# A Mamba-2 block with a ternary feed-forward net: y and x1 turned by DMA instead of on TensorE

## The edit

TensorE's transposes of y and x1 are gone, with their PSUM banks. ScalarE and VectorE now make the hi and lo f16 parts while tokens still lie on the partitions, from SBUF: y's in y16, which lies over the gate's buffer zs2, x1's in a new tile x16. The RMS scale is folded into that split. SyncE then issues DMA transposes: two per chunk for y, each of 128 partitions x 1024 f16 (hi and lo of 512 columns, 256 KB) with a semaphore of its own, and one of the same size for x1. yT has one buffer, so y's transposes of chunk c wait for the product with W_out of chunk c-1; that product moves behind y of chunk c. x1's norm and transpose move later too. The lags are another set (not shown in full), and the dummy matmuls at the start are fewer before the sums and more before the first tile's transposes of the convolution's output.

```diff
...
+        x16 = sb("x16", [P, 2, D], F16)
...
+        y16 = zs2[:, :, :].rearrange("p s n -> p (s n)").bitcast(F16).rearrange("p (s w i n) -> p s w i n", s=2, w=2, i=2)
...
-                if c:
-                    plan.append(("x1_norm", t, c - 1))
                 if ahead and c < 3:
                     plan.append(("u_scale", t + 1, c))
-                if last:
-                    spare(early)
-                plan.append(("y_chunk", t, c, 0))
+                plan += [("y_chunk", t, c, 0), ("y_chunk", t, c, 1), ("rms", t, c), ("rms_scale", t, c), ("turn_y", t, c)]
                 if c:
-                    plan.append(("turn_x1", t, c - 1))
-                plan += [("y_chunk", t, c, 1), ("rms", t, c), ("rms_scale", t, c)]
+                    plan.append(("project", t, c - 1))
+                    if c + 1 < NC:
+                        plan.append(("res", t, c + 1))
                 spare(filler, 2 if c >= NC - 2 else 1)
                 if last:
-                    spare(early, 2)
+                    spare(early, 3)
                 else:
                     plan += [("cb", t, c + 1), ("gate", t, c + 1, 0)]
                 if done is not None and f < NC:
                     plan.append(("ffn_last", done, f))
-                plan.append(("turn_y", t, c))
                 spare(filler)
                 if done is not None and f < NC:
                     plan.append(("ffn_store", done, f))
@@ -339,17 +337,15 @@
                     plan += [("gate", t, c + 1, 1), ("xdt", t, c + 1), ("xs", t, c + 1), ("decay", t, c + 1)]
                 else:
                     spare(early)
+                if c:
+                    plan += [("x1_norm", t, c - 1), ("turn_x1", t, c - 1)]
                 spare(filler)
                 if ahead and c == NC - 2:
                     plan.append(("u_split", t + 1))
-                plan.append(("project", t, c))
                 spare(filler)
-                if c + 2 < NC:
-                    plan.append(("res", t, c + 2))
-            spare(early)
-            plan.append(("x1_norm", t, NC - 1))
-            spare(early)
-            plan.append(("turn_x1", t, NC - 1))
+            plan.append(("project", t, NC - 1))
+            spare(early, 2)
+            plan += [("x1_norm", t, NC - 1), ("turn_x1", t, NC - 1)]
...
-        WARM = {'wsum': 12, 'tr': 0, 'y_state': 1, 'new_state': 0, 'y_chunk': 0, 'turn_y': 0, 'turn_x1': 2}
+        WARM = {'wsum': 1, 'tr': 9, 'y_state': 0, 'new_state': 0, 'y_chunk': 0, 'turn_y': 0, 'turn_x1': 3}
...
-            def turn_y(t, c):
-                k = NC * t + c
-                if t == 0:
-                    keep_warm(WARM["turn_y"], "yt", k, 0)
-                for w in range(2):
-                    pe.wait_ge(sem["y_norm"], k + 1)
-                    bank = take("yt", k, w)
-                    for x in range(XB):
-                        i = nc.tensor.transpose(bank[:, x * P:(x + 1) * P],
-                                                y[:, (XB * w + x) * P:(XB * w + x + 1) * P], ident[:, :])
-                    i.then_inc(sem["yt_full"], 1)
-
             def project_out(t, c):
                 k = NC * t + c
                 pe.wait_ge(sem["wout_lo"], XT)
                 bank = take("po", k)
                 for x in range(XT):
-                    pe.wait_ge(sem["yT_lo"], 2 * k + x // XB + 1)
+                    pe.wait_ge(sem[f"yT_in{x // XB}"], 16 * (k + 1))
                     for yi, wi in ((0, 0), (0, 1), (1, 0)):
-                        i = mm(bank[:, :], yT[:, yi * XT + x, :], Wout[:, wi, x, :],
+                        i = mm(bank[:, :], yT[:, (x // XB * 2 + yi) * XB + x % XB, :], Wout[:, wi, x, :],
                                start=(x == 0 and yi == wi), stop=(x == XT - 1 and yi == 1))
                 i.then_inc(sem["po_full"], 1)
 
-            def turn_x1(t, c):
-                k = NC * t + c
-                if t == 0:
-                    keep_warm(WARM["turn_x1"], "xt", k)
-                pe.wait_ge(sem["x1_norm"], k + 1)
-                bank = take("xt", k)
-                for kd in range(KD):
-                    i = nc.tensor.transpose(bank[:, kd * P:(kd + 1) * P], x1[:, c, kd * P:(kd + 1) * P], ident[:, :])
-                i.then_inc(sem["xt_full"], 1)
-
             def up(t, e):
                 pe.wait_ge(sem["ffn_ready"], 1)
-                pe.wait_ge(sem["x1T_lo"], NC * (t + 1))
+                pe.wait_ge(sem["x1T_in"], 16 * NC * (t + 1))
...
-                    ve.wait_ge(sem["yt_full"], 2 * k)
+                    ve.wait_ge(sem["y_lo"], 2 * k)
...
-                for w in range(2):
-                    hi, lo = (yT[:, i * XT + XB * w:i * XT + XB * w + XB, :].rearrange("p x n -> p (x n)")
-                              for i in range(2))
-                    ve.wait_ge(sem["yT_hi"], 2 * k + w + 1)
-                    ve.wait_ge(sem["po_full"], k)
-                    v.scalar_tensor_tensor(lo, bank_of["yt", k, w][:, :], NORM_GAIN, hi, ALU.mult,
-                                           ALU.subtract).then_inc(sem["yT_lo"], 1)
+                for w, cols in enumerate(halves):
+                    hi, lo = (y16[:, c % 2, w, i, :] for i in range(2))
+                    ve.wait_ge(sem["y_hi"], 2 * k + w + 1)
+                    v.scalar_tensor_tensor(lo, y[:, cols], st[:, t % 2, c, 1:2], hi, ALU.mult,
+                                           ALU.subtract).then_inc(sem["y_lo"], 1)
...
-                hi, lo = (x1T[:, i, :, c * P:(c + 1) * P] for i in range(2))
-                bv = bank_of["xt", k][:, :].rearrange("p (k n) -> p k n", k=KD)
-                ve.wait_ge(sem["x1T_hi"], k + 1)
-                v.scalar_tensor_tensor(lo, bv, NORM_GAIN, hi, ALU.mult, ALU.subtract).then_inc(sem["x1T_lo"], 1)
+                ve.wait_ge(sem["x1_hi"], k + 1)
+                v.scalar_tensor_tensor(x16[:, 1, :], x1[:, c, :], NORM_GAIN, x16[:, 0, :], ALU.mult,
+                                       ALU.subtract).then_inc(sem["x1_lo"], 1)
...
-                se.wait_ge(sem["y_gate"], 2 * (k - 2) + 2)
+                for half_in in ("yT_in0", "yT_in1"):
+                    se.wait_ge(sem[half_in], 16 * (k - 1))
...
-                act(yT[:, 0:XT, :].rearrange("p x n -> p (x n)"), y, ACT.Square,
+                act(y16[:, c % 2, 0, :, :].rearrange("p i n -> p (i n)"), y, ACT.Square,
                     accum_out=ss).then_inc(sem["y_ss"], 1)
 
             def rms_scale(t, c):
                 k = NC * t + c
                 se.wait_ge(sem["rms_r"], k + 1)
-                act(y, y, ACT.Copy, scale=st[:, t % 2, c, 1:2]).then_inc(sem["y_norm"], 1)
-
-            def turn_y(t, c):
-                k = NC * t + c
-                for w in range(2):
-                    hi = yT[:, XB * w:XB * w + XB, :].rearrange("p x n -> p (x n)")
-                    se.wait_ge(sem["yt_full"], 2 * k + w + 1)
-                    se.wait_ge(sem["y_ss"], k + 1)
-                    act(hi, bank_of["yt", k, w][:, :], ACT.Copy, scale=NORM_GAIN).then_inc(sem["yT_hi"], 1)
+                se.wait_ge(sem["y_ss"], k + 1)
+                for w, cols in enumerate(halves):
+                    act(y16[:, c % 2, w, 0, :], y[:, cols], ACT.Copy, scale=st[:, t % 2, c, 1:2]).then_inc(sem["y_hi"], 1)
...
-                se.wait_ge(sem["xt_full"], k + 1)
-                se.wait_ge(sem["gate_full"], ET * t)
-                se.wait_ge(sem["wout_lo"], XT)
-                act(x1T[:, 0, :, c * P:(c + 1) * P], bv, ACT.Copy, scale=NORM_GAIN).then_inc(sem["x1T_hi"], 1)
+                se.wait_ge(sem["x1_norm"], k + 1)
+                se.wait_ge(sem["x1T_in"], 16 * k)
+                act(x16[:, 0, :], x1[:, c, :], ACT.Copy, scale=NORM_GAIN).then_inc(sem["x1_hi"], 1)
...
-                then(g.tensor_scalar(r, ss, 1.0 / DI, RMS_EPS, ALU.mult, ALU.add))
+                then(g.tensor_scalar(r, ss, 1.0 / (DI * NORM_GAIN ** 2), RMS_EPS / NORM_GAIN ** 2, ALU.mult, ALU.add))
...
+            def turn_y(t, c):
+                k = NC * t + c
+                sy.wait_ge(sem["po_full"], k)
+                if c == 0:
+                    sy.wait_ge(sem["cs_done"], 2 * t + 2)
+                for w in range(2):
+                    sy.wait_ge(sem["y_lo"], 2 * k + w + 1)
+                    nc.sync.dma_start_transpose(
+                        yT[:, 2 * XB * w:2 * XB * (w + 1), :],
+                        y16[:, c % 2, w, :, :].rearrange("p i n -> p (i n)")).then_inc(
+                            sem[f"yT_in{w}"], 16)
+
+            def turn_x1(t, c):
+                k = NC * t + c
+                sy.wait_ge(sem["x1_lo"], k + 1)
+                sy.wait_ge(sem["gate_full"], ET * t)
+                sy.wait_ge(sem["wout_lo"], XT)
+                nc.sync.dma_start_transpose(
+                    x1T[:, :, :, c * P:(c + 1) * P].rearrange("p i k n -> p (i k) n"),
+                    x16[:, :, :].rearrange("p i n -> p (i n)")).then_inc(sem["x1T_in"], 16)
...
```

(63 more changed lines are left out.)

## The computation

```
x = u                                            # (4, 1024, 512) f32
zxbcdt = x @ W_in.T                              # z 1024, xBC 1280, dt 16
xBC = silu(causal_conv4(xBC) + conv_b)           # x 1024, B 128, C 128
dt  = softplus(dt + dt_bias);  dA = cumsum(dt * -exp(A_log)) per chunk
y   = y_diag + y_off + Dp * x                    # state space scan, 16 heads of 64
yg  = y * silu(z)
yg  = yg * rsqrt(mean(yg * yg, axis=-1) + EPS)   # RMS norm over 1024
x1  = layernorm(x + (yg * norm_w) @ W_out.T)     # W_out: 512 x 1024
hid = silu(x1 @ ternary(W_up).T) * (x1 @ ternary(W_gate).T)   # 2048
out = layernorm(x1 + hid @ ternary(W_down).T)
```

## Where the time went without the edit

| what | value |
|---|---|
| time, median of 3 | 1745.38 us (1744.13 to 1745.7) |
| profiled execution, its own time | 1743.44 us |
| its span, mean granted clock | 1742.2 us, 0.971 |
| PE busy | 1616.6 us (93%) |
| DVE, ACT, POOL busy | 1169.2 (67%), 734.3 (42%), 339.2 (19%) |
| chain that ended last, by engine | PE 67%, DVE 11%, ACT 7%, POOL 4%, issue 4% |
| DMA | 46.47 MB, mean 27 GB/s; the queue's share of the 16 engines 7.7% |

### Its profile

The page is one execution under the profiler, slowest core; times in us unless marked ns, Lnnn a source line. Parts: engine busy times, 40 slices in busy tenths (PEclk is TensorE's granted clock), DMA queues, the critical chain, the costliest instruction groups (busy, mean ns, idle before and its releaser), DMA issues.

```text
span 1742.2 us, 22244 instructions
## 1 busy us (share of the span) xinstructions
PE 1616.6 (93%) x8370; PEld 860.4 (49%) x8370; DVE 1169.2 (67%) x2051; ACT 734.3 (42%) x1159; POOL 339.2 (19%) x415
## 2 busy tenths in 40 slices
PE   5658899999999999999999999999999999999898
PEld 3445545555444554455444555455544554455443
DVE  6755757766856677577766768676775668656444
ACT  5765644335433454334533345334533345333322
POOL 1003400242001410143001420033100340024200
PEclk9769999999999999999999999999999999989899
DMA  7132100000000000001000000000000000000000
GB/s 255 38 121 79 55 1 1 20 25 31 1 14 18 19 25 1 14 19 43 1 14 7 25 31 1 14 19 19 25 1 13 25 13 1 14 1 25 13 0 24
DMA packets 26634, 46.47 MB, mean 27 GB/s; under 512 B 8608, under 2 KB 9120, under 8 KB 25504
## 3 DMA queue, kind: packets, MB, share of 16 engines
q1 hardware_dynamic: 26528, 45.06, 7.7%
HBM read 36.26 MB, written 8.39 MB: 26 GB/s over the span
## 4 chain that ended last, share of the span: by engine, by line
PE 67%; DVE 11%; ACT 7%; POOL 4%; issue 4%; DVEq 0%; ACTq 0%; POOLq 0%
PE psF L736 24%; PE psM L558 15%; PE psF L745 10%; PE psM L715 5%; PE psM L692 3%; PE psF L715 3%; POOL S L1445 2%; PE psM L611 1%; PE psM L704 1%; DVE st L1079 1%; DVE work L1026 1%; PE psF L660 1%; DVE x L1088 1%; ACT work L1251 1%; ACT work L1319 1%
## 5 line engine op out<-in xcount | busy, mean ns | idle before, releaser
L736 PE MATMUL psF<-x1T,Wup 128*128 128x512 f16 x1024 | 243.5, 381 | 3.9 <-DVE work L1108 2.5
L736 PE MATMUL psF<-x1T,Wgate 128*128 128x512 f16 x1024 | 241.9, 379 | 0.0
L558 PE MATMUL psM<-uTs,Win 128*128 128x512 f16 x960 | 222.8, 385 | 8.2 <-DVE Win L848 7.3
L745 PE MATMUL psF<-Wdown,hid 128*128 128x512 fp8e4 x1024 | 228.7, 379 | 0.4 <-DVE hid L1118 0.4
L558 PE MATMUL psM<-Win,uTs 128*128 128x512 f16 (+1 forms) x1152 | 198.9, 322 | 1.5 <-issue 1.4
L1118 DVE TENSOR_TENSOR hid<-work,hid 128x512 f16<-128x512 f32 x128 | 97.7, 764 | 143.4 <-ACT hid L1355 143.4
L957 DVE SCALAR_TENSOR_TENSOR work<-work,cw 128x512 f32<-128x512 f32 x240 | 179.8, 749 | 5.7
L1364 ACT ACTIVATE work<-psF,wsc 128x512 f32<-128x512 f32 x128 | 88.0, 688 | 222.5 <-PE psF L736 211.9
L1428 POOL TENSOR_TENSOR work<-xtok,dts 128x1024 f32<-128x1024 f32 x28 | 53.3, 1903 | 575.5 <-ACT xtok L1270 575.5
L736 PEld LDWEIGHTS psF<-x1T,Wgate 128*128 128x128 fp8e4 x1024 | 100.3, 98 | 121.0 <-issue 0.4
L736 PEld LDWEIGHTS psF<-x1T,Wup 128*128 128x128 fp8e4 x1024 | 99.9, 98 | 120.5 <-DVE work L1108 5.4
(11 more groups left out here) (208 smaller groups left out, 2270.4 us busy)
## 6 DMA issues: line engine op xcount, KB each, us to landing
uTf<-in_uT SPq DMA_DIRECT2D x8, 1024.0 KB, 5.5
res<-in_u SPq DMA_DIRECT2D x32, 256.0 KB, 2.7
out_y<-x SPq DMA_DIRECT2D x32, 256.0 KB, 2.0
hid<-in_W_inT SPq DMA_DIRECT2D x4, 512.0 KB, 8.4
work<-in_W_inT SPq DMA_DIRECT2D x1, 2048.0 KB, 9.5
hid<-in_W_upT SPq DMA_DIRECT2D x2, 1024.0 KB, 6.4
hid<-in_W_gateT SPq DMA_DIRECT2D x2, 1024.0 KB, 5.5
hid<-in_W_downT SPq DMA_DIRECT2D x2, 1024.0 KB, 5.4
```

The lines of the kernel that those rows point to most:

```text
L558: i = mm(bank, w if channels_out else x, x if channels_out else w, start=(kd == 0 and wi == ui), stop=(kd == KD - 1 and wi == 1))
L736: ins = mm(bank[:, :], Wm[:, kd, e * P:(e + 1) * P], x1T[:, i, kd, :], start=(kd == 0 and i == 0), stop=(kd == KD - 1 and i == 1))
L745: ins = mm(bank[:, :], hid[:, i, n, c * P:(c + 1) * P], Wdown[:, h * EH + n, :], start=(n == 0 and i == 0), stop=(n == EH - 1 and i == 1))
```

## Measured

The edit saved 2.4% of the run time.

The changed kernel takes 1704.12 us (median of 4, 1702.59 to 1704.75) against 1745.32 us: a ratio of 0.9764, 95% interval 0.9747 to 0.9781, or 41 us less. The forecast was 1700 us.

A forecast was written before the change was run, and what follows sets the result against it. TensorE, busy 193.5 of 200 us in a middle stretch, was taken to bound the kernel. The terms summed as 1745 - 43 - 25 + 14 + 10 = 1701 us, forecast as 1700 us, range 1658 to 1780.

The forecast's parts named there:

- 43 us of its work leave the path: TensorE's transposes of y and x1 go: 28 us for y and 15 us for x1, by their spacing.
- 2 us in the last tile: Last tile: 2 us more for running at a lower clock, counted within the 10 us expected there.
- 25 us would go: TensorE's 44.5 us idle before the transposes: 25 us gone through the W_out product's slack mid-tile, the rest returning as other waits.
- work moved to VectorE costs nothing until somebody waits for it: In the middle stretch VectorE is busy 138 of 200 us, so work moved there was taken as free until awaited.
- 14 us for x1's last transpose at seven seams: At the ends of 7 tiles, few projections cover x1's last transpose before the feed-forward net: 2 us each, 14 us more.
- a transpose of 5 to 6 us: DMA transpose of 256 KB, issue to landing: estimated at twice the 2.7 us of a plain load that size.
- 10 us more in the last tile: Last tile, y's and x1's transposes uncovered: 11 us, less 3 for hops saved, plus 2 for a lower clock.
- The other side, a far slower transpose: DMA queue: at 20 us each, 96 transposes take 1920 us, the kernel ending near 1950; chance of any slower result 0.22.
- 25 us to the good and 24 to the bad: Terms besides the 43 us: 25 us of idle time gone, against 14 us at seams and 10 in the last tile.

## Review

### Why the prediction was right, and where it was right by luck

- **TensorE bounds the kernel, and 43 us of its work leave the path: right, and the main cause.** TensorE is busy 1576.7 us instead of 1616.6 us, 39.9 us less, for a span that is 40.9 us shorter; the middle tiles are 6.3 us shorter each (201.7 to 195.4 us, mean of five), and one of them has 5.55 us less to do. The forecast worked out 43 us from the spacing of the transposes. Putting 12 real transposes per chunk back, without their waits, cost 31.7 us; their spacing of 0.109 us makes 42 us of 384, and about 7 us less were lost to the low clock in that run (mean granted clock 0.972 instead of 0.967, an estimate from span and clock), 2 us less to waits. With dummy products of 768 instructions the rise was 80.5 us, 0.105 us each. The forecast had no term for the clock, apart from 2 us in the last tile: the mean fell from 0.971 to 0.967, which by the same estimate took back about 5 us.

- **Of the 44.5 us that TensorE idled before the transposes, 25 us would go: wrong in size.** All 44.5 went, and so did 15.9 us before the transposes of the convolution's output (22.3 to 6.4), but total idle time fell from 125.6 to 124.6 us only. 25.5 us stand before the decay product, which had none, 16.8 us before products that wait for a DMA transpose (13.5 so named and 3.3 at the end of tile 0), and 10.4 us for an eviction near the start. The largest, 16.2 us in seven waits of 2.1 to 2.4, comes from the change itself: the hi and lo parts are made while the source is in SBUF, not from PSUM, and the retuned order puts VectorE's steps beside GpSimd's two 1.9 us products. VectorE's 1.41 us pair took 2.47 us there and a 0.29 us instruction, which the change only moved, 1.81 us. With GpSimd's products made to wait for that pair, the kernel took 1687.07 us, 17 us less, of which 5 us are idle time and the rest faster work at a higher mean clock. The forecast had said that work moved to VectorE costs nothing until somebody waits for it. Somebody did, and GpSimd, which the forecast left out, had a part in it.

- **14 us for x1's last transpose at seven seams (the ends of tiles, where the feed-forward net waits for it): too much, it cost 3.3 us at the first and nothing at the other six.** The term stood on a transpose of 5 to 6 us; it is 3.0 to 3.2 us, about as long as a plain load of the same size (2.9). But the margin at those six is 0.8 us: with every transpose done twice, five of them had a wait of 2.1 us and one of 4.3, the middle tiles took 4.0 us more each, and the kernel 1744.9 us. With the latency that the forecast assumed, a term near its 2 us per seam would have been there (5 to 6 us less 3.0, less the margin of 0.8: 1 to 2 us of wait each, an estimate).

- **10 us more in the last tile: too much.** x1's transpose leaves TensorE idle for 8.6 us, where the hops of before had 4.0 and 1.4, and y's for 1.0 us, where they had 1.6 and 1.1. That is 1.5 us more idle time, and the last stretch as a whole is 7.4 us shorter.

- **The other side, a far slower transpose: not so at 3 us.** The run with all of them twice shows how near it is: 3 us of latency more for each, 6 for the second half of y, is worth the whole gain.

So the total (44 us forecast, 41 measured) was right because the one large term was. That the rest did not spoil it is luck: the forecast's other terms, 25 us to the good and 24 to the bad, nearly cancelled, and the measured idle time changed by 1 us only because waits that the forecast did not name came in place of those that went.

### What to carry to other kernels

On an engine that is busy 97% of a stretch, as TensorE is here, work without a wait is worth about its start-to-start spacing; idle time beside it should be counted as staying until it is shown which wait comes next. A move of a step's source from PSUM to SBUF must be checked against what the neighbour engine is doing at that moment, since durations taken from the old place may not hold. And where a transfer is "hidden", find by how much: here 0.8 us of margin per tile stood between a gain of 41 us and a kernel where 3 us more per transfer left none.

### What was not expected of the hardware

- **VectorE and GpSimd hold each other up over SBUF.** In the kernel before, VectorE's split read PSUM and one SBUF tile and took 0.66 to 0.69 us in all 64 cases, and another instruction of that kind, the gate's, took its usual 0.69 us under a GpSimd product; after, the split reads two SBUF tiles and took 0.74 or 0.75 us in the 55 cases without a GpSimd product beside it and 1.63 to 2.40 in the nine with one. A 128x128 tensor_scalar took 1.81 us beside a GpSimd product, ending 0.08 us after it, and 0.29 without. It goes the other way too: a GpSimd instruction of 128x1, 0.23 us in the median, took up to 1.24 us, and most of the long ones lay beside VectorE products with two SBUF inputs; GpSimd's busy time rose from 339.2 to 392.9 us, nearly all of it in instructions of that size (its spans are rough). The kernel before already had this in one place: VectorE's product for hid took 2.04 us under a GpSimd product and 0.69 without. The Trainium skill, "SBUF — State Buffer", section "SBUF: two separate sides", says that VectorE (with two SBUF inputs, or in a two-port mode) and GpSimd take a shared port pair as "an exclusive lock, not a bandwidth split". The runs agree: VectorE stood still for about the rest of a 1.9 us product, and the time came back when GpSimd was made to wait.

- **The same wait can cost very different amounts of clock.** TensorE's wait of 2.1 to 2.4 us, once in each of seven tiles, was followed by a stretch of low clock in five of seven cases in the changed kernel (3.4 us at 0.59 in the one shown) and in two of seven with the transposes put back. With the decay product moved, four of the six waits of 2.4 us were followed by one three times as long (12.3 us at 0.58) and two by none. What decides it was not tried; at 0.58 of the clock 12.3 us lose some 5, so a wait of that length was worth between 2.3 and about 7.5 us.

- **An f32 product of 128x128 columns is two TensorE instructions and a transpose of the same size one**: the rise was 0.105 us for each of 768 instructions of the first kind, and twelve of the second start 0.109 us apart.
